# Scan: products without a reader on TensorE in the first beats of the first two units

## What was changed

A new helper `keep_busy(u, n, count)` issues `count` bf16 products of the 128x128 identity with the first 512 columns of the resident weights. They act only for the first chunk of units 0 and 1, and write `bank[3][1]`, which unit 3 first uses in a later beat. They wait for nothing. In TensorE's program order they stand ahead of the waits of the gates (40 for unit 0, none for unit 1), of the first gradients (16 and 12), of the third gradient (4 each) and of the transposes of X0 (4 each).

```diff
+            def keep_busy(u, n, count):
+                if n.first and u < 2:
+                    for _ in range(count):
+                        mm(bank[UNITS - 1][1][:, :], t.ident_bf[:, :], t.w_cut[:, 0:BLK])
+
             def gates(u, n):
                 if n.first:
+                    keep_busy(u, n, 40 if u == 0 else 0)
                     pe.wait_ge(w_loaded[u], 16 * 4)
                 pe.wait_ge(loaded[u], n.dma[32])
                 pe.wait_ge(o_done, n.once)
...
             def grads01(u, n):
+                keep_busy(u, n, 16 if u == 0 else 12)
                 pe.wait_ge(grads_in, n.once)
                 grads(u, (0, 1)).then_inc(G01_ps, 1)
 
             def grads2(u, n):
+                keep_busy(u, n, 4)
                 pe.wait_ge(G01_done, n.once)
                 grads(u, (2,)).then_inc(G2_ps, 1)
...
             def x0t(u, n):
+                keep_busy(u, n, 4)
                 pe.wait_ge(X0_done, n.once)
```

## What the kernel has to compute

```python
def step(carry, inp):
    w0_, w1_, w2_ = carry
    qi, ki, vi, lr0i, lr1i, lr2i = inp
    gate = ki @ w0_
    hb = ki @ w2_
    sg = silu(gate)
    hidden = sg * hb
    dhidden = vi @ w1_.transpose(0, 2, 1)
    dhbm = dhidden * sg
    dgate = dhidden * hb
    dgba = silu_backprop(dgate, gate)
    w1g = newtonschulz5(jnp.einsum('bch,bcd->bhd', hidden * lr1i, vi))
    w0g = newtonschulz5(jnp.einsum('bcd,bch->bdh', ki * lr0i, dgba))
    w2g = newtonschulz5(jnp.einsum('bcd,bch->bdh', ki * lr2i, dhbm))
    ...  # w += its gradient, then each w is scaled back to its first column norms
    oi = silu(qi @ w0_) * (qi @ w2_) @ w1_
    return ((w0_, w1_, w2_), oi)

# newtonschulz5: G is divided by its norm, then two rounds of
#   A = X @ X.T; Bm = b * A + c * (A @ A); X = a * X + Bm @ X
```

## Baseline

| what | value |
|---|---|
| time, median of 3 executions | 2313.24 us (2311.0 to 2313.93) |
| profiled execution: its own time, and the span of its profile | 2313.72 us, 2311.8 us |
| TensorE busy, share of the span | 2015.0 us, 87% |
| TensorE's granted clock, mean of the span | 0.964 |
| granted clock from 880 to 910 us | 0.50 |
| 910 to 915, 915 to 920, 920 to 925, 925 to 930 us | 0.81, 0.53, 0.50, 0.60 |
| 930 to 1500 us | 1.00 |
| TensorE busy from 900 to 905, 905 to 910, 910 to 915 us | 0.74, 3.82, 2.90 us |

### Its profile

How to read it: one execution, slowest core, us unless ns; L and a number is a source line. 1 busy time by engine, 2 the same in 40 slices (tenths; PEclk the granted TensorE clock), 3 DMA queues, 4 the chain that set the end, 5 groups by cost and what they waited for, 6 DMA issues and landing times. The chain is left out here.

```text
span 2311.8 us, 45080 instructions
## 1 busy us (share of the span) xinstructions
PE 2015.0 (87%) x15568; PEld 1338.3 (58%) x15568; DVE 1634.2 (71%) x3677; ACT 1182.4 (51%) x2232; POOL 796.4 (34%) x645
## 2 busy tenths in 40 slices
PE   6989998889996884889899899744899999889998
PEld 3646665556564553667777677533565665555655
DVE  6786676667874773788888888723567676666885
ACT  3543235553322674888888888721342334654322
POOL 3435750007641442233222332211231763003661
PEclk9999999999998996999999999967899999999999
DMA  4551118982214444111111110042020114994120
GB/s 173 197 181 59 57 41 185 213 189 58 62 37 160 164 155 156 35 45 41 41 43 47 46 41 24 13 143 104 19 65 27 40 50 92 215 213 125 54 65 25
DMA packets 249554, 213.82 MB, mean 92 GB/s; under 512 B 154252, under 2 KB 213204, under 8 KB 249392
## 3 DMA queue, kind: packets, MB, share of 16 engines
q1 hardware_dynamic: 226352, 173.82, 27.2%
q0 software_dynamic: 18432, 21.07, 3.2%
q10 hardware_dynamic: 4608, 16.78, 1.8%
HBM read 93.99 MB, written 113.34 MB: 90 GB/s over the span
## 5 line engine op out<-in xcount | busy, mean ns | idle before, releaser
L825 PE MATMUL ffn_gu<-ffn_x_hi,w_cut 128*128 128x512 bf16 x1920 | 615.2, 382 | 5.6 <-ACT ffn_sg L647 3.1
L647 ACT ACTIVATE ffn_sg<-ffn_gu 128x512 f32<-128x512 f32 x240 | 143.0, 596 | 538.6 <-PE ffn_gu L825 538.5
L1860 ACT ACTIVATE scan_arena<-scan_ps 128x512 bf16<-128x512 f32 (+4 forms) x640 | 329.5, 579 | 77.6 <-PE scan_ps L1930 49.9
L825 PE MATMUL ffn_gu<-ffn_x_lo,w_cut 128*128 128x512 bf16 x960 | 366.8, 382 | 0.0
L563 POOL DMA_INDIRECT ffn_arena<-ys,ffn_r_idx x192 | 205.9, 1072 | 459.6 <-DMA ys<-ffn_slot_temps 368.8
L863 PE MATMUL ffn_out<-w_cut,ffn_h_hi 128*128 128x256 bf16 x1920 | 327.4, 273 | 19.2 <-DVE ffn_h_lo L1164 18.6
L1149 DVE TENSOR_TENSOR ffn_su<-ffn_sg,ffn_gu 128x512 f32<-128x512 f32 x240 | 164.6, 686 | 216.8 <-PE ffn_gu L825 207.6
L825 PEld LDWEIGHTS ffn_gu<-ffn_x_hi,w_cut 128*128 128x128 bf16 x1920 | 190.4, 99 | 211.8 <-issue 11.0
L863 PE MATMUL ffn_out<-w_cut,ffn_h_lo 128*128 128x256 bf16 x960 | 261.6, 272 | 0.0
L1930 PE MATMUL scan_ps<-scan_arena 128*128 128x128 bf16 x2688 | 238.8, 220 | 13.5 <-ACT scan_arena L1860 9.5
L555 POOL DMA_INDIRECT xs<-ffn_arena,ffn_r_idx x192 | 197.8, 1030 | 128.4 <-issue 85.3
(11 more groups left out here) (255 smaller groups left out, 3831.2 us busy)
## 6 DMA issues: line engine op xcount, KB each, us to landing
ys<-ffn_slot_temps SPq DMA_DIRECT2D x128, 256.0 KB, 3.0
xs<-ffn_arena ACTq DMA_DIRECT2D x32, 512.0 KB, 2.8
cols<-qkv_cols SPq DMA_DIRECT2D x8, 1536.0 KB, 5.4
ffn_slot_temps<-ffn_w_dram SPq DMA_DIRECT2D x12, 768.0 KB, 4.6
rows<-qkv_rows SPq DMA_DIRECT2D x8, 1036.0 KB, 8.6
scan_rows<-rows SPq DMA_DIRECT2D x32, 259.0 KB, 2.9
scan_cols<-cols SPq DMA_DIRECT2D x32, 256.0 KB, 2.7
ffn_slot_temps<-down_s_dram SPq DMA_DIRECT2D x16, 384.0 KB, 3.5
```

The lines of the kernel that those rows point to most:

```text
L647: nc.scalar.activation(sg[:, f % 2, :], g_ps[f % 2][:, :], ACT.Silu)\
L825: ins = nc.tensor.matmul(out[:, :], w(v, f, a, kk), xp[:, b.j, kk, :], start=(kk == 0 and n == 0), stop=(kk == KK - 1 and n == 2))
L1860: return nc.scalar.activation(out, in_, ACT.Copy, scale=scale)
```

## Measured

The kernel now needs 1.6% more time.

The changed kernel takes 2350.08 us in the median (2348.18 to 2351.57) against 2313.34 us before (2311.0 to 2313.93): a ratio of 1.016, with a 95% interval of 1.0143 to 1.0178. That is 36.7 us more, where some 2.5 us more, 2315.5 us, were forecast.

What follows compares the result with a forecast made beforehand. One dependent chain was taken to set the end at the scan's start, with TensorE at half clock until about 929 us. Later gates +7.4, returns -6.6, products ahead of transposes +1.7 gave +2.5 us: 2315.5 us, range 2310.5 to 2320.

Steps and rivals of the forecast that it cites:

- products ahead of transposes: Scan's start: the 4 products ahead of each X0 transpose do not fit into waits, costing 0.86 us twice, 1.7 us.
- The step on the first 40 products: Before unit 0's gates: about 3.5 us of real waiting; 40 products end at about 905 us, gates some 7.4 us late.
- The step on the returns: Scan's start, after the first 40 products: full clock gives back about half of each TensorE link, 6.6 us in all.
- the fall of the clock in the thin stretch after unit 0's transposes: After the transposes at the scan's start: a clock falling again would add one or two us more.
- the strongest way to faster: Scan's start: TensorE leaves barrier near 890 us, clock rises within 3 us, 40 products end about 900 us; 2308 us.

## Review

### Why the prediction was wrong

**The step that failed, and the main cause.** The prediction added up three terms, all of them at the scan's start: 7.4 us for later gates, less 6.6 us for the full clock, plus 1.7 us for products ahead of transposes. All that comes behind the start it put at nothing, without a reason; there 33.8 of the 36.7 us were lost. The added products also move code. The 84 products and their 84 weight loads are 168 instructions ahead of the loop over the chunks, and moved by that much, the loop no longer stays in TensorE's instruction store from one turn to the next. With 84 one-column products in an idle stretch before the scan, and none of the change in it, the kernel took 2348.17 us, against 2312.35 us without them; with the whole change and 8 such products (16 instructions) more it took 2315.78 us. In the changed kernel TensorE stops twice at each of the five jumps to the loop's head, ten stops of 2.76 to 3.49 us, 30.3 us in all, and 145 instruction packets are fetched instead of 100. Five turns of the loop, timed at the same GpSimd instruction (`scan_g_norm` of one unit), take 394.87 us (1006.05 to 1400.92) instead of 361.10 us (1004.45 to 1365.55). That is 33.8 us of the 36.7 us.

**Why a shift does it.** A turn of the loop is 780 products with as many weight loads, and 57 waits, register operations and a branch in the instruction stream as built: 1617 instructions. How many fill a block can be estimated: in and just ahead of the first turn of the kernel before, the packets come 11.2 us apart (958.2 to 1025.3 us, six steps), and in that time TensorE starts some 121 products and 121 weight loads (5190 of each in 480 us); with the waits between them that is about 251, and I take the power of two, 256. Six blocks of 256 are 1536, so the loop touches seven blocks, or eight where its head lies in the last 80 instructions of one. The rows place the head: in the changed kernel TensorE stops, starts one product, and stops again, so the first block ends about 4 instructions behind the head, and eight blocks are touched. By the shifts, the head lay about 172 instructions ahead of a block's end in the kernel before (seven blocks, no refetch); 4 ahead both with the change and with 84 small products in its place (eight, refetched); 68 ahead with 52 small products added to the kernel before (eight, refetched, 2336.9 us); and about 12 behind it with the change and 8 small products more (seven, no refetch). All five kernels agree. A turn fetches nine packets, 45 over five turns. The first starts at 1031.0 us, ahead of the jump, and eight follow from 1034.6 to 1097.1 us. That these are one block behind the loop's end and the eight of the loop is argued from the times; no row says which code a packet carries.

The Trainium skill, "Runtime: NRT & Kernel Launch", section "Instruction fetch mechanics", has TensorE's instruction memory as a FIFO of 128 KiB refilled in blocks of 16 KiB, 256 instructions, and says that a taken branch whose target is not held forces a fetch before execution goes on. The packets of 16.4 KB, the estimate of about 251 instructions a block and the stops of about 3 us agree. The two-page window that it names there does not fit: in the kernel before, a loop of 1617 instructions ran from 1030 to 1399 us without a packet.

**The clock made it somewhat worse.** At each of the five pairs of stops the clock falls to 0.50 (from 1039.4, 1117.9, 1196.4, 1274.9 and 1353.4 us). Stretches of the changed kernel around the first pair:

```profile
1020.00:1030.00 10.00, 8.28 (x98) 6.36 (x97) 9.76 (x23) 7.98 (x16) 5.35 (x3) 1.00 0.09 28
1030.00:1040.00 10.00, 4.87 (x56) 3.94 (x54) 3.71 (x7) 5.84 (x10) 0.00 (x0) 0.97 0.26 85
1040.00:1045.00 5.00, 4.59 (x41) 3.42 (x41) 3.61 (x4) 1.78 (x3) 0.00 (x0) 0.50 0.01 4
1045.00:1050.00 5.00, 4.53 (x40) 2.71 (x38) 4.64 (x16) 4.28 (x10) 4.29 (x3) 0.88 0.00 0
```

The stops are 30.3 of the 33.8 us. The remaining 3.4 us or so go with the half clock: in the first turn 5.8 us at 0.50 follow the second stop, and the turn loses 1.3 us beyond its stops; in the last it is 2.9 us, and 0.4 us are lost. The three turns between lie between, in the same order. No run isolates the clock.

**The step on the first 40 products: right in what it cost.** It said that most of the 13.75 us of waiting lay before the barrier, that the products would end some 7.4 us after the loads had landed, and that the clock would rise 4 to 6 us after they began. The gates came 7.0 us later, counted from the first load (10.43 against 3.46 us), and 7.4 us later in the run with 8 small products more (10.89); the clock rose somewhat earlier than said, at 896.05 us, 3.4 us after the products began at 892.63 us (0.50 up to 896 us, 0.99 from there to 900 us). The 4 to 6 us came from no row.

**The step on the returns: right in kind, too large.** It gave back 6.6 us by the full clock and charged 1.7 us for the products ahead of the transposes. With 16 instructions more, so that the loop is held again, the transposes of unit 1 came 4.0 us later than before (47.98 against 43.95 us after the first load); 7.4 plus 1.7 less 4.0 leaves a return of about 5.1 us. Part of the miss goes with the fall of the clock in the thin stretch after unit 0's transposes, which was named as possible: 0.68 between 925 and 930 us, where the gates of unit 2 (1.13 us for four products) still take as long as at half clock.

**The sum, and the strongest way to faster.** The forecast of 2315.5 us is close to what was measured when the shift of the code is compensated: 2315.78 us. That it is so close is in part luck: the return was too large by some 1.5 us, and the kernel before was at 2312.35 us in those runs, so the rise was 3.4 us, not 2.5. As a forecast for the changed kernel it failed, since the shift is part of the change. The way to faster, a TensorE that leaves the barrier near 890 us, did not come: its first product started at 892.63 us, 0.03 us after the first load was issued.

### What to carry to other kernels

A change of the code ahead of a long loop also moves the loop in the instruction stream, and a loop near the size of what the engine keeps can fall out of it by a few instructions: look at the instruction queue's packets and for "issue" stops at the loop's jumps before judging what an edit did. To tell the two apart, add as many cheap instructions in an idle stretch ahead of the loop; a few more can put the loop back. And a wait shown ahead of the first product of a phase reaches back over the barrier: only the part behind it can be filled.

### What the hardware showed that was not expected

- A jump to code that TensorE no longer holds stops it for 2.76 to 3.49 us for each block, or once for 3.97 to 4.49 us a turn where the first block still has about 68 instructions to run; over five jumps that was 30.3 and 20.7 us.
- Code that by the count touches seven blocks of 16.4 KB is kept over all turns, without a packet from 1030 to 1399 us in the kernel before (7 between 960 and 1400 us); touching an eighth made these 7 packets 49 or 50. Nothing between the two was seen: it is all kept, or all fetched again.
- Adding 16 instructions made the changed kernel 34.3 us faster.
